# Four attention layers and an MLP on eight cores: loads at the start, values of layer 1, MLP blocks, the last store and the order table

### What does this kernel compute?

```python
# per batch element: x is 128 x 512, ctx is 128 x 512 (B = 32), float32
x = L0(x, ctx)      # Mn = Wn.norm(x)+bn; Mm = Wm.norm(ctx)+bm; A = softmax(Mn^T Mm); Wo.((Wl.ctx+bl) A^T)+bo + x
x = L1(x, ctx)      # 32 query heads, 8 key/value heads of 16: q = x Wq+bq, k = ctx Wk+bk, v = ctx Wv+bv
                    # layer_norm(softmax(q k^T / 4 + mask) v Wo + bo + x)
x = L2(x, ctx)      # 16 heads of 32, keys and values from layer_norm(ctx), x + tanh(gate) * attention
x = L3(ctx, x)      # 16 heads, keys and values from [ctx; x] (256 keys), then
                    # out = rmsnorm(attention + x); gelu(out @ mlp_w1 + b1) @ mlp_w2 + b2 + x    (512 -> 2048 -> 512)
return x
```

### Which lines change?

Six things: (1) x of a batch element is loaded right behind its context, ahead of the layer-0 weights, and the fold of two layer-0 weights is made later; the idle products on the identity are 8 before the first work, 1 behind the first Mm, 3 behind the first Mn; (2) the values' weights of layer 1 are stored without padding, the product is 128 wide, and VectorE spreads it into zeroed places, which GpSimd clears; (3) the xT and cT of the two pairs lie in one tensor, and an MLP product from f = 8 on takes both, 512 wide; (4) the last batch element's sum and store are in two halves; (5) new tables (slots of jobs, of weight splits, engines, norms); (6) 24 jobs are in AHEAD, and so precede the turning in their slot, in TensorE's order and in the order of the banks.

```diff
+ROWS1, ROWS3 = P + 3 * D, 3 * D
+        self.turned = sb("turned_hi", [P, GROUPS, DC, GP], F32R), sb("turned_lo", [P, GROUPS, DC, GP], F32R)
+        self.xT, self.cT = ([t[:, n, :, :] for t in self.turned] for n in range(GROUPS))
-        padded = lambda t, odd: t.rearrange("p c (g two s) -> p c g two s", two=2, s=32)[:, :, :, odd, odd * 16:(odd + 1) * 16]
...
+        self.stream.add(("kv1", 0), self.a["weights"][FIRST_PIECE["kv1"]], halves(*self.weight("kv1"), 0))
...
-L0_NORMS = {-2: [("stats", 1, 0), ("stats", 1, 1), ("stats", 2, 0)], -1: [("norm", 1, 1), ("stats", 2, 1), ("norm", 1, 0)],
-            2: [("norm_by_dve", 2, 1), ("norm", 2, 0)], 4: [("stats", 3, 0)], 5: [("stats", 3, 1)], 6: [("norm", 3, 0)], 7: [("norm", 3, 1)]}
+L0_NORMS = {-2: [("stats", 1, 0), ("stats", 1, 1), ("stats", 2, 0)], -1: [("norm", 1, 0), ("norm", 1, 1), ("stats", 2, 1)],
+            3: [("norm_by_dve", 2, 1), ("norm", 2, 0), ("stats", 3, 0)], 4: [("stats", 3, 1)], 6: [("norm_by_dve", 3, 0), ("norm", 3, 1)]}
...
-AHEAD = set()
+AHEAD = {("Mm", -1, 0), ("Mn", -1, 0), ("Mn", -1, 2), ("k", 2, 2), ("k", 4, 0, 0), ("k", 4, 0, 1), ("k", 4, 1, 1), ("k", 5, 0, 0), ("o", 3, 0),
+         ("o", 5, 1), ("q", 0, 0), ("q", 0, 3), ("q", 3, 1), ("q", 4, 1), ("q", 5, 0), ("u", 0), ("u", 2), ("u", 3), ("v", 0, 0, 0),
+         ("v", 0, 1, 0), ("v", 4, 1, 0), ("v", 4, 1, 1), ("v", 5, 0, 0), ("v", 5, 0, 1)}
+CLEARED_AT = (0, 5)
+SPINS = {"fold": 8, "Mm": 1, "Mn": 3, "high": 0}
...
+    LAST = [(b, slice(0, D)) for b in range(B - 1)] + [(B - 1, slice(0, D // 2)), (B - 1, slice(D // 2, D))]
...
+        both = [t[:, :, :, :].rearrange("p g c t -> p c g t") for t in core.turned]
...
-                    for g in range(GROUPS):
-                        if g or f >= self.EARLY:
-                            last = core.project(pe, up[f % 4][:, g * GP:(g + 1) * GP], (hi, lo), slice(n * P, (n + 1) * P), rT[g])
+                    if f < self.EARLY:
+                        last = core.project(pe, up[f % 4][:, GP:], (hi, lo), own, core.cT)
+                    else:
+                        last = core.project(pe, up[f % 4][:, :].rearrange("p (g t) -> p g t", g=GROUPS), (hi, lo), own, both)
...
-        for b in range(B):
+        for n, (b, cols) in enumerate(self.LAST):
...
-            dve.tensor_tensor(self.y[:, b, :], self.down[b][:, :], core.x[:, b, :], ALU.add).then_inc(self.result, 1)
+            dve.tensor_tensor(self.y[:, b, cols], self.down[b][:, cols], core.x[:, b, cols], ALU.add).then_inc(self.result, 1)
...
                 sp.dma_start(c_sb[:, b, :], a["ctx"][b]).then_inc(l0.c_loaded[b], 16)
+                sp.dma_start(core.x[:, b, :], a["x"][b]).then_inc(l0.x_loaded[b], 16)
                 if b == 0:
                     sp.dma_start(l0.w_sb[:, :, :], a["l0_weights"]).then_inc(l0.w_loaded, 16)
-                sp.dma_start(core.x[:, b, :], a["x"][b]).then_inc(l0.x_loaded[b], 16)
...
                 last.then_inc(mm_done, 1)
+                if w in SPINS and b == 0:
+                    spin(w)
...
-                    width = V1_WIDTH if layer == 1 else D
+                    width = P if layer == 1 else D
...
+                        dve.wait_ge(pads_cleared, e + 1)
+                        to = to.rearrange("p (g s d) -> p g s d", s=4, d=16)[:, :, 0:4:3, :]
+                        dve.tensor_tensor(to, by_head(mm[k][:, 0:P]), by_head(rows[:, 0:P]), ALU.add).then_inc(mm_kept[k], 1)
...
-            for t in core.weight("kv1"):
-                pool.memset(as_f32(t[:, DC * P:DC * (P + V1_WIDTH)]), 0.0).then_inc(l0.cleared, 1)
...
+            def clear_pads(e):
+                if e == 0:
+                    jobs.wait_made(pool, mm_done, [("V", -1, B - 1), ("Mm", -1, B - 1)])
+                else:
+                    pool.wait_ge(scored, nth(-1))
+                pool.memset(v_sb[e][:, 0:G * V1_WIDTH], 0.0).then_inc(pads_cleared, 1)
```

More of the change, by code:

```diff
@@ L57 @@
 V1_WIDTH = 256
-ROWS1, ROWS3 = V1_WIDTH + 3 * D, 3 * D
+ROWS1, ROWS3 = P + 3 * D, 3 * D
 def as_f32(ap):
@@ L180, in __init__ @@
         self.lo = [sb(f"w_lo{k}", [P, SLOT], F32R) for k in range(4)]
-        self.cT = sb("cT_hi", [P, DC, GP], F32R), sb("cT_lo", [P, DC, GP], F32R)
+        self.turned = sb("turned_hi", [P, GROUPS, DC, GP], F32R), sb("turned_lo", [P, GROUPS, DC, GP], F32R)
+        self.xT, self.cT = ([t[:, n, :, :] for t in self.turned] for n in range(GROUPS))
         self.mask1, self.mask2, self.mask3 = sb("mask1", [P, B, P]), sb("mask2", [P, B, P]), sb("mask3", [P, B, 2 * P])
@@ L184, in __init__ @@
         self.warm = sb("warm", [P, 1])
-        self.xT = sb("xT_hi", [P, DC, GP], F32R), sb("xT_lo", [P, DC, GP], F32R)
         self.q0, self.k0 = sb("q0", [P, DC * GP]), sb("k0", [P, 2048])
@@ L205, in kv1 @@
     def kv1(self):
-        return [(chunks(t[:, 0:DC * P], DC), chunks(t[:, DC * P:DC * (P + V1_WIDTH)], DC)) for t in self.weight("kv1")]
+        return [(chunks(t[:, 0:DC * P], DC), chunks(t[:, DC * P:2 * DC * P], DC)) for t in self.weight("kv1")]
     def q1_view(self, tile):
@@ L223, in project @@
         for c in range(DC):
-            last = split_product(pe, to, hi[:, c, cols], lo[:, c, cols], src[0][:, c, :], src[1][:, c, :], c == 0, c == DC - 1)
+            last = split_product(pe, to, hi[:, c, cols], lo[:, c, cols], src[0][:, c], src[1][:, c], c == 0, c == DC - 1)
         return last
@@ L237, in context @@
         def context(session):
-            flat = [t[:, :, :].rearrange("p c t -> p (c t)") for t in self.cT]
+            flat = [t.rearrange("p c t -> p (c t)") for t in self.cT]
             self.stream.add(("ctx", session), self.a["ctxT"][session % GROUPS], halves(*flat, 0))
-        (k_hi, v_hi), (k_lo, v_lo) = self.kv1()
-        cuts = [(k_hi, k_lo, lambda st: chunks(st[:, 0:DC * P], DC))]
-        padded = lambda t, odd: t.rearrange("p c (g two s) -> p c g two s", two=2, s=32)[:, :, :, odd, odd * 16:(odd + 1) * 16]
[L244 to L247, removed]
+        self.stream.add(("kv1", 0), self.a["weights"][FIRST_PIECE["kv1"]], halves(*self.weight("kv1"), 0))
         context(0)
@@ L307 @@
 FIRST = [sum(TILES_OF[layer] for layer, _ in SESSIONS[:e]) for e in range(len(SESSIONS) + 1)]
-PLACED = [(-1, -1, ("Mm", -1, 0)), (-1, -1, ("Mn", -1, 0)), (-1, 2, ("Mn", -1, 1)), (-1, 2, ("Mm", -1, 1)), (-1, 2, ("V", -1, 0)),
[19 rows of a table removed]
-SPLITS = [(-1, 5, ("kv1", 0), None), (-1, 8, ("ctx", 0), None), (-1, 9, ("q1", 0), None), (-1, 13, ("q1", 1), None), (-1, 14, ("o1", 0), None),
[7 rows of a table removed]
-LO_PACE = [(1, 4), (0, 3), (4, 2), (1, 4), (0, 2), (0, 4), (3, 3)]
-TURNED_BY_ACT = [[True, False, True, True], [True, False, False, True], [False, False, True, True], [True, False, True, False],
-                 [False, True, True, False], [True, False, False, False], [True, False, True, True]]
@@ L350 @@
[L350 to L354, removed]
@@ L356 @@
-HI_BY_ACT = {("ctx", 0), ("ctx", 1), ("ctx", 4), ("down0", 0), ("down0", 1), ("k2", 0), ("o2", 0), ("o2", 1), ("o3", 0), ("o3", 1), ("q1", 0),
-             ("q2", 0), ("q2", 1), ("q3", 0), ("q3", 1), ("up0", 0), ("up1", 0), ("up1", 1), ("v2", 0), ("v2", 1), ("v3", 0)}
-AHEAD = set()
+PLACED = [(-1, -1, ("Mm", -1, 0)), (-1, -1, ("Mn", -1, 0)), (-1, 1, ("Mm", -1, 1)), (-1, 1, ("Mn", -1, 1)), (-1, 2, ("V", -1, 0)),
[20 rows of a table added]
+SPLITS = [(-1, 5, ("kv1", 0), None), (-1, 9, ("ctx", 0), None), (-1, 11, ("q1", 0), None), (-1, 13, ("q1", 1), None), (-1, 14, ("o1", 0), None),
[7 rows of a table added]
@@ new lines @@
+LO_PACE = [(1, 3), (4, 2), (4, 4), (1, 2), (2, 4), (1, 0), (1, 4)]
+TURNED_BY_ACT = [[True, False, True, True], [True, False, False, True], [False, False, True, True], [False, True, False, False],
+                 [True, True, False, True], [True, False, True, False], [True, True, True, True]]
+KEPT_BY_ACT = {("k", 2, 0), ("k", 2, 2), ("k", 2, 3), ("k", 3, 0), ("k", 3, 1), ("k", 3, 2), ("k", 3, 3), ("k", 4, 0, 1), ("k", 4, 1, 1),
+               ("k", 4, 3, 1), ("k", 5, 0, 0), ("k", 5, 1, 1), ("k", 5, 2, 0), ("k", 5, 3, 0), ("k", 5, 3, 1), ("q", 1, 0), ("q", 1, 2),
+               ("q", 2, 0), ("q", 2, 2), ("q", 3, 0), ("q", 3, 2), ("q", 4, 1), ("q", 4, 2), ("q", 4, 3), ("q", 5, 0), ("q", 5, 3), ("v", 2, 0, 0),
+               ("v", 3, 0, 0)}
@@ new lines @@
+WEIGHED_AT = [-9, -4, -1, 4, 8, 12, 17, 20, 24, 29, 32, 35, 40, 43, 48, 53, 56, 61, 65, 68, 72, 76, 79, 84]
+HI_BY_ACT = {("ctx", 1), ("ctx", 4), ("ctx", 5), ("down0", 0), ("k2", 0), ("o1", 1), ("o2", 0), ("o2", 1), ("o3", 0), ("o3", 1), ("q2", 0),
+             ("q2", 1), ("q3", 0), ("q3", 1), ("up0", 0), ("up1", 0), ("up1", 1), ("v2", 0), ("v2", 1), ("v3", 1)}
+AHEAD = {("Mm", -1, 0), ("Mn", -1, 0), ("Mn", -1, 2), ("k", 2, 2), ("k", 4, 0, 0), ("k", 4, 0, 1), ("k", 4, 1, 1), ("k", 5, 0, 0), ("o", 3, 0),
+         ("o", 5, 1), ("q", 0, 0), ("q", 0, 3), ("q", 3, 1), ("q", 4, 1), ("q", 5, 0), ("u", 0), ("u", 2), ("u", 3), ("v", 0, 0, 0),
```

(101 more changed lines are left out.)

### Where does the old version spend its time?

The page is one execution under the profiler, slowest core; times in us unless marked ns, Lnnn a source line. Parts: engine busy times, 40 slices in busy tenths (PEclk is TensorE's granted clock), DMA queues, the critical chain, the costliest instruction groups (busy, mean ns, idle before and its releaser), DMA issues.

```text
span 404.9 us, 9365 instructions; the slowest of 8 cores (401.2 to 405.1 us)
## 1 busy us (share of the span) xinstructions
PE 381.3 (94%) x3276; PEld 322.3 (80%) x3276; DVE 264.6 (65%) x1044; ACT 226.8 (56%) x758; POOL 238.5 (59%) x218
## 2 busy tenths in 40 slices
PE   5799999798999998989999999999999999999996
PEld 5466777587887887878898789877778998989885
DVE  3786755887999779737523765587794599491302
ACT  2669537899896867577625557659375341111100
POOL 3457873779875446878603644987887655851000
PEclk9899999999999999999999999999999999999999
DMA  7601636113401000263300100320402033330002
GB/s 198 199 1 54 194 106 158 52 54 106 149 11 53 2 2 16 89 202 110 129 6 2 54 2 2 104 70 37 133 4 94 9 105 104 106 104 2 0 2 104
DMA packets 9518, 29.65 MB, mean 73 GB/s; under 512 B 1152, under 2 KB 1280, under 8 KB 9472
## 3 DMA queue, kind: packets, MB, share of 16 engines
q1 hardware_dynamic: 9328, 29.04, 22.6%
q10 hardware_dynamic: 144, 0.02, 0.0%
HBM read 28.00 MB, written 1.05 MB: 72 GB/s over the span
## 4 chain that ended last, share of the span: by engine, by line
PE 70%; POOL 9%; DVE 7%; issue 7%; ACT 5%; DMA 1%; DVEq 0%; ACTq 0%; POOLq 0%
PE t_mm L72 13%; PE t_mm L74 13%; PE t_mm L73 13%; PE t_mm L820 7%; POOL w_lo L165 3%; PE t_sc L810 3%; POOL t_probs L1293 3%; PE t_sc L72 3%; PE t_sc L74 3%; PE t_sc L73 3%; PE t_o L864 2%; ACT t_probs L990 2%; PE t_o L830 2%; DMA stage<-in_ctxT 1%; DVE t_masked L1134 1%
## 5 line engine op out<-in xcount | busy, mean ns | idle before, releaser
L1293 POOL TENSOR_TENSOR t_probs<-t_probs,t_recip 128x512 f32<-128x512 f32 x96 | 102.3, 1071 | 68.6 <-DVE t_recip L1141 68.2
L165 POOL TENSOR_TENSOR w_lo<-stage,w_hi 128x512 fp32r<-128x512 f32 (+1 forms) x75 | 99.7, 1349 | 24.7 <-DVE w_hi L158 18.3
L990 ACT ACTIVATE t_probs<-t_masked,t_neg_max 128x128 f32<-128x128 f32 (+1 forms) x256 | 106.2, 421 | 11.7 <-DVE t_neg_max L1134 11.4
L1134 DVE CUSTOM_DVE_ANT_0 t_masked<-t_sc,mask 128x128 f32<-128x128 f32 (+1 forms) x256 | 67.2, 319 | 3.6 <-issue 3.4
L820 PE MATMUL t_mm<-identity,t_probs 128*128 128x128 f32 x384 | 57.5, 278 | 5.9 <-POOL t_probs L1293 5.7
L820 PEld LDWEIGHTS t_mm<-identity,t_probs 128*128 128x128 f32 x384 | 43.1, 141 | 19.1 <-POOL t_probs L1293 8.6
L990 ACT ACTIVATION_READ_ACCUMULATOR t_probs<-t_masked,t_neg_max 128x1 f32 x256 | 49.4, 193 | 0.0
L72 PE MATMUL t_mm<-xT_hi,w_hi 128*128 128x256 f32 x160 | 46.3, 289 | 0.8 <-DVE xT_lo L1087 0.7
L974 ACT ACTIVATE t_probsT<-t_mm 128x512 f32<-128x512 f32 x52 | 30.8, 592 | 25.7 <-PE t_mm L820 24.9
L74 PE MATMUL t_mm<-xT_hi,w_lo 128*128 128x256 f32 x160 | 44.6, 279 | 0.0
L73 PE MATMUL t_mm<-xT_lo,w_hi 128*128 128x256 f32 x160 | 44.6, 279 | 0.0
(11 more groups left out here) (188 smaller groups left out, 945.9 us busy)
## 6 DMA issues: line engine op xcount, KB each, us to landing
stage<-in_weights SPq DMA_DIRECT2D x37, 512.0 KB, 3.3
stage<-in_ctxT SPq DMA_DIRECT2D x4, 512.0 KB, 4.7
l_c_sb<-in_ctx SPq DMA_DIRECT2D x4, 256.0 KB, 6.7
x_cur<-in_x SPq DMA_DIRECT2D x4, 256.0 KB, 7.3
t_r<-in_ctx SPq DMA_DIRECT2D x2, 512.0 KB, 7.1
out<-t_probsT SPq DMA_DIRECT2D x4, 256.0 KB, 2.1
t_rows<-in_rows SPq DMA_DIRECT2D x1, 896.0 KB, 7.5
t_rows<-in_rows SPq DMA_DIRECT2D x1, 768.0 KB, 7.9
```

Of the source, the lines that this page charges most:

```text
L165: pool.tensor_tensor(lo, source(self.stage(n)), as_f32(hi), ALU.subtract).then_inc(self.lo_done, 1)
L990: last = act.activation(probs[:, t % RING, cols], masked[:, t % RING, cols], ACT.Exp, scale=-1.0, bias=neg_max[:, t % RING, n:n + 1], accu ...
L1134: last = dve.tensor_tensor_reduce(out=masked[:, t % RING, cols], in0=sc[t % TOGETHER][:, cols], in1=mask, scale=-1.0, scalar=-MASKED, op0= ...
L1293: pool.tensor_tensor(p, p, recip[:, t % RING, 0:H].unsqueeze(2).to_broadcast([P, H, BANK // H]), ALU.mult).then_inc(scaled, 1)
```

### How long did it take before?

| what | before |
|---|---|
| time, median of 3 runs (lowest to highest) | 407.69 us (407.6 to 407.91) |
| profiled execution, its own time / its span on the slowest core shown | 407.15 us / 404.9 us |
| span of the cores | 401.2 to 405.1 us |
| TensorE matmul busy | 381.3 us (94%), x3276 |
| VectorE, ScalarE, GpSimd busy | 264.6 us, 226.8 us, 238.5 us |
| chain that ended last | PE 70%, POOL 9%, DVE 7%, issue 7%, ACT 5%, DMA 1% |
| moved from memory | 28.00 MB, 72 GB/s over the span |

### Did it help?

Change in run time: -1.6%.

The changed kernel takes 401.51 us (median of 4 runs, 401.2 to 401.81) against 407.8 us (407.6 to 408.18) for the kernel before on the same chip: ratio 0.9841, 95% interval 0.9819 to 0.9863, some 6.3 us less. The forecast was 401.4 us. The profiled execution took 401.81 us, its slowest core 400.0 us.

What follows compares the result with a forecast made beforehand. TensorE was taken to bound the kernel from about 40 us on, with a ladder of small steps through all engines before. Terms 3 + 1.5 + 0.3 + 0.5 + 1 = 6.3 us less gave 401.4 us, range 397.0 to 405.5 us.

Steps and rivals of the forecast that it cites:

- The table's term: New order tables: products put ahead fill part of TensorE's 5.5 us wait for scaled probabilities before turning them; 1 us less.
- Values of layer 1: Layer 1: 48 products shrink from 256 to 128 columns; half of 0.12 us each would be 2.9 us, counted as 1.5 us.
- Start: First 40 us: idle products may keep TensorE's clock up (2.5 of 3.7 us), x ahead of weights helps; together 3 us less.
- MLP: MLP: two 256-wide products (0.24 us) become one 512-wide (0.23 us), 96 times almost nothing; at most 0.5 us, 0.3 in the sum.
- End: Last addition, 0.69 us behind the last product: in halves, the first store starts early; 0.5 us less.
- the way to 409 us: Clock falls anyway; new order delays keeping products in three shared banks, 0.2 us at some twenty slots; slower by over 0.2%: 0.07.

### Why the time came out as predicted, and the steps that missed

The time fell from 407.8 to 401.51 us, and 401.4 us had been predicted, but by a sum whose terms were mostly wrong and made up for each other: that the total met is luck, and what the argument carried is the direction.

**Main cause.** The new order of the work gives most of it: the tables that say in which slot (step of the schedule) and on which engine each piece is made, and what goes first in a slot. With the tables and the norms' slots of before put back, and all else of the change kept, the kernel took 406.6 us; so the order gives some 5 of the 6.3 us, and the other parts together 1.35 us by the medians (0.45% by the ratio, interval 0.18 to 0.73%, in the old order). Within the order, taking the jobs back from ahead of the turning (TensorE's transposes of the probabilities) cost 2.4 us (403.95 us). The remainder cannot be shared out between slots and engines: with only the engines and paces of before the kernel took 410.84 us, 3.2 us more than before the change. The gain lies in layers 0 and 1: on cores at full clock layer 0 went from 54.7 to 53.5 us on the best (54.0 to 54.4 us on three others), the two sessions of layer 1 from 88.5 to 86.2 us, while layer 2 kept 69 us. From the first statistics of x to the end these cores gained 3.6 to 4.2 us (394.8 to between 391.2 and 390.6). The slowest core gained 5.4 us: it needed 398.3 us for this way before (3.5 us more than a core at full clock) and 392.9 us now (2.3 us more).

**The table's term was the step that failed most.** It was put at 1 us, from TensorE's 5.5 us of waiting for scaled probabilities. That list names only the waits that stand out; the order gave some 5 us, of which 3.8 us show on cores at full clock (394.4 us with the order of before, 390.6 us with the new one, from the first statistics of x to the end). That wait was hardly the place: on an undisturbed core it went from 5.5 us before the change to 5.3 us. TensorE's busy time hardly changed (381.3, 381.4 us on the slow cores), so the room was all idle time of TensorE, 23.6 us by the page before; that number, and not one group of waits, was the upper limit of what an order could give. How much of it this order would give, no row of before shows.

**Values of layer 1.** 1.5 us had been counted for 48 products half as wide, by halving their pitch of 0.12 us. With the product made 256 wide again the kernel took 401.81 us, 0.3 us more. A float32r product of 128 columns has a pitch (from start to start) of 0.111 us in the trace, one of 256 0.119 us. The Trainium skill (TensorE: Matmul & The Clock Gate, section LDWEIGHTS (loading the stationary operand)) puts the load of a stationary operand at its columns over 1.2 in ns, an estimate of 107 ns for 128 columns; the trace agrees in size with pitches of 0.109 to 0.112 us for products with 128 moving columns, float32r products and transposes alike, though the loads themselves are listed with 0.19 us for float32r and 0.14 us for transposes, each overlapping the product before it. Whether the load is the floor was not tried.

**Start.** 3 us had been counted: 2.5 us for a clock kept up by idle products and about 0.5 us for x. The clock fell on four of eight cores of the traced execution all the same (six before), to 0.50 at 9 us instead of 13 to 15 us. This is worth 0.6 us on most such cores: before, the way from the first statistics of x to the fifth tile took 15.05 us on five of them against 14.35 us at full clock; with the old order and the new start it is 14.45 us with the early fall. The price itself was read too high: 3.7 us were summed over the slow products of the slowest core, but that core, with the longest fall, reached its fifth tile only 1.75 us later than a core at full clock (16.10 us). x ahead of the weights gives 0.5 us. Together some 1.1 us. The new order pays 1.15 us of its own there: in the changed kernel the fifth tile comes after 15.5 us at best, even at full clock, and only by the 13th is the way shorter than before (34.5 against 34.8 us); with all other tables those of before, the new slots of the norms alone moved the fifth tile from 14.35 to 15.8 us. Half of the cores then paid for a new fall near 74 us, after TensorE had been busy 1.5 of 4 us on one of them: the slowest of them needed 2.3 us more from the first statistics of x to the end than the best. With 18 idle products put into the wait ahead of it no core fell there, but they took 4.0 us, and the kernel was 1.7 us slower (403.24 us). The Trainium skill (TensorE: Matmul & The Clock Gate, section HAM oscillation — how this bites in real kernels) describes such a fall after a wait for data between bursts of products; the trace agrees, 0.50 from 74 us on, behind a wait of 2.4 us.

**MLP.** 0.3 us had been counted for 96 pairs of 256-wide products that become one of 512, "almost nothing"; the stage lost 1.0 us (67.4 to 66.4 us from the first product of the second layer on), also in the old order. The prediction's own readings, 0.24 against 0.23 us 96 times, give 0.96 us, so this was a sum not worked out. By the starts two of 256 take mostly 0.235 to 0.240 us and one of 512 0.227 us: 96 times 0.011 us.

**End.** 0.5 us had been counted for the last sum and store in two halves. From the last product to the end it is 3.7 to 4.0 us, 3.6 us before (3.5 us with the halves and the order of before): next to nothing gained. Each half addition takes 0.42 us (0.69 us for a whole one), and a 128 KB store lands after 2.0 us, as one of 256 KB does.

**What held:** the direction, and that products put ahead of the turning of the probabilities gain time. Of the way to 409 us, that the clock falls all the same and a new order delays the shared banks, the first half came; of the second nothing shows in the time.

### What carries over to other kernels?

A new order table has all idle time of the bounding engine as its upper limit, not the one wait that a list names; its lists of slots and engines are one fitted set and are judged only together (the new slots with the old engines took 9.3 us more than with the new ones here). Before counting a narrower product as cheaper, read the pitch of a product of the new width in the trace: here 128 columns took 0.111 us and 256 took 0.119 us. Compare stages on cores at full clock first, and then ask what the slowest core pays on top.

### What did the runs show of the hardware that was not expected?

- Pitch of products with 128 stationary columns at full clock: 128 moving columns 0.111 us, 256 0.117 to 0.120, 512 0.227 to 0.236. Halving 256 saves 7%, halving 512 about 48%.
- A float32 product of 128 columns that is no transpose stands as two matmuls in the trace and took 0.22 us (18 in 4.02 us); a transpose of the same size took 0.11 us (four in 0.44 us).
- What a stretch at 0.50 cost depended on when it came. In the changed kernel a fall at 9 us cost nothing that shows up to the fifth tile (15.5 to 16.0 us with it, 15.5 to 16.4 us without); without the four further idle products a fall at 12.5 to 14.5 us cost 1.0 us (16.5 us), and in the kernel before one near 15 us cost 0.7 us.
- How long TensorE waited near 74 us did not alone decide whether its clock fell: in the changed kernel the cores that waited 1.7 to 2.4 us fell and those that waited 1.0 to 1.1 us did not, but with the order of before one core kept 1.00 after 2.2 us and another fell after 1.2 us.
- The store of 128 KB and that of 256 KB both took 2.0 us from issue to landing.
